# Two passes instead of three in a chunked recurrence: a sigmoid as the first guess, and chunk starts read one chunk back by a matmul

**Trace summary.** One profiled execution on the slowest core, in us unless ns is written; L12 is line 12 of the kernel. 1 busy time (PEld: TensorE's weight loads), 2 busy tenths in 40 slices (PEclk: granted clock), 3 DMA queues, 4 the chain that ended last, 5 costly groups with the idle time before them and its releaser, 6 DMA issues.

```text
span 486.5 us, 7989 instructions
## 1 busy us (share of the span) xinstructions
PE 440.8 (91%) x3287; PEld 174.0 (36%) x3287; DVE 311.3 (64%) x582; ACT 290.7 (60%) x502; POOL 12.9 (3%) x15
## 2 busy tenths in 40 slices
PE   7787899989899998899999999999999889976993
PEld 2333322232244432232344422233443235533592
DVE  2597978899678565698696656976324556134314
ACT  4433787766784674587846756787777563343351
POOL 9100000000000000000000000000000000000000
PEclk9898999999999999999999999999999999997897
DMA  8200270007200000027000000000000000000003
GB/s 304 64 1 3 65 131 1 1 1 146 50 2 3 1 0 1 1 55 141 3 2 1 1 1 2 1 0 2 3 1 1 0 1 1 1 2 1 1 0 88
DMA packets 6388, 13.22 MB, mean 27 GB/s; under 512 B 1488, under 2 KB 3792, under 8 KB 6224
## 3 DMA queue, kind: packets, MB, share of 16 engines
q1 hardware_dynamic: 6352, 12.71, 11.2%
HBM read 9.20 MB, written 3.41 MB: 26 GB/s over the span
## 4 chain that ended last, share of the span: by engine, by line
PE 68%; DVE 19%; ACT 8%; issue 2%; POOL 1%; SPq 0%; DMA 0%; DVEq 0%; ACTq 0%; POOLq 0%
PE O L772 11%; DVE part_max L1216 8%; PE R L820 6%; PE T L757 6%; PE T L737 4%; PE R L737 3%; PE R L929 3%; PE R L757 3%; PE R L669 3%; PE R L661 3%; PE R L890 3%; PE R L917 2%; PE R L904 2%; PE T L640 2%; PE R L851 2%
## 5 line engine op out<-in xcount | busy, mean ns | idle before, releaser
L1070 ACT ACTIVATE probs<-T 128x512 f32<-128x512 f32 x163 | 91.0, 599 | 39.8 <-PE T L757 39.2
L1216 DVE TENSOR_REDUCE part_max<-T 128x1 f32<-128x512 f32 x153 | 98.9, 681 | 23.8 <-PE T L737 23.5
L1216 DVE TENSOR_REDUCE part_max<-R 128x1 f32<-128x512 f32 x103 | 67.4, 681 | 7.4 <-PE R L737 7.0
L772 PE MATMUL O<-probs,VT 128*32 128x512 f32 x512 | 67.8, 603 | 0.0
L1070 ACT ACTIVATE probs<-R 128x512 f32<-128x512 f32 x93 | 52.7, 601 | 16.9 <-PE R L757 16.3
L757 PE MATMUL T<-QX,KX 99*128 99x512 bf16 x163 | 54.6, 382 | 3.0 <-DVE part_max L1216 2.2
L737 PE MATMUL T<-KX,QX 96*128 96x512 bf16 x153 | 52.2, 386 | 3.2 <-DVE part_max L1216 1.5
L737 PE MATMUL R<-KX,QX 96*128 96x512 bf16 x103 | 35.5, 384 | 1.3 <-DVE part_max L1216 0.7
L757 PE MATMUL R<-QX,KX 99*128 99x512 bf16 x93 | 32.0, 383 | 1.9 <-DVE qk_rest L1195 0.9
L820 PE MATMUL R<-xp,abd 128*128 128x512 f32 x64 | 30.2, 599 | 0.2 <-DVE xp L1182 0.2
L757 PEld LDWEIGHTS T<-QX,KX 99*128 99x128 bf16 x163 | 14.5, 97 | 40.6 <-DVE part_max L1216 15.9
(11 more groups left out here) (230 smaller groups left out, 618.0 us busy)
## 6 DMA issues: line engine op xcount, KB each, us to landing
qk_scratch<-qk_part SPq DMA_DIRECT2D x12, 192.0 KB, 3.0
zs<-early SPq DMA_DIRECT2D x1, 2048.0 KB, 8.5
QX<-qk_scratch SPq DMA_DIRECT2D x6, 256.0 KB, 5.4
KX<-qk_scratch SPq DMA_DIRECT2D x6, 256.0 KB, 5.5
result<-probs SPq DMA_DIRECT2D x2, 512.0 KB, 5.2
s_rest<-rest SPq DMA_DIRECT2D x1, 946.0 KB, 11.4
X<-x SPq DMA_DIRECT2D x2, 384.0 KB, 12.8
QX<-qk_scratch SPq DMA_DIRECT2D x6, 128.0 KB, 5.4
```

What stands on the lines that cost most here:

```text
L772: last = mm(O[h * HP:(h + 1) * HP, :], VT[b % 2][:, j, h, :], probs[:, u % 2, h, :], start=(j == 0), stop=(j == KT - 1))
L1070: A(probs[:, u % 2, h, :], ring["scores", b, u, h], ACT.Exp, scale=HD ** -0.5).then_inc(g["exp_done"], 1)
L1216: nc.vector.tensor_reduce(part_max[:, row, kh:kh + 1], ring["max_piece", b, half, i], AX_X, ALU.max).then_inc(g["max_red"], 1)
```

**Starting point.**

| what | us |
|---|---|
| median of 3 runs (lowest to highest) | 485.3 (481.92 to 486.17) |
| the profiled execution, its span | 488.32, 486.5 |
| busy: TensorE, VectorE, ScalarE | 440.8, 311.3, 290.7 |
| first matmul of the recurrence starts | 458.5 |
| passes one, two and three begin | 458.5, 461.7, 470.3 |
| last sigmoid ends, store is issued | 478.06, 478.74 |
| mean granted TensorE clock | 0.973 |

**Task.**

```python
def _L1_ffn_ref(x, W, V, gamma, beta):
    Wx = jnp.einsum('bti,hi->bth', x, W)
    flat = Wx.reshape(B * T, H)
    mean = jnp.mean(flat, axis=0)
    var = jnp.var(flat, axis=0)
    Wx = ((flat - mean) * jax.lax.rsqrt(var + BN_EPS) * gamma + beta).reshape(B, T, H)
    Vt = V.T
    def step(yt, wx_t):
        yt = jax.nn.sigmoid(wx_t + yt @ Vt)
        return (yt, yt)
    y0 = jnp.zeros((B, H), dtype=Wx.dtype)
    _, ys = jax.lax.scan(step, y0, jnp.swapaxes(Wx, 0, 1))
    return jnp.swapaxes(ys, 0, 1)
...
    t = t + _L1_ffn_ref(_ln_t(t), L1_ffn_W, L1_ffn_V, L1_ffn_gamma, L1_ffn_beta)
```

**Change tried.** The two-step first pass goes. ScalarE first takes one sigmoid of the not yet scaled last inputs (`wx` of step 7), with the batch norm's scale and shift as the activation's operands, once for each runner. Then two passes of eight steps run. Step 0 of each pass has no `y0`: `v_rec` is multiplied with the `ys` of step 7, read one chunk to the left, a second matmul with `v_cross` (V in the corner that takes the first half of the sequence to the second, zeros elsewhere; GpSimd writes it once, early) fills the first chunk's column, and the identity matmul comes last. The matmul and copies that move the starts to `y0` stay once, now in the last pass behind step 0, for the check at the end. VectorE scales `wx` in four pieces, the last behind the first guess.

```diff
-FIRSTS = (6, 0, 0)
-WARM = sum(L - first for first in FIRSTS[:-1])
+PASSES = 2
+WARM = 1 + (PASSES - 1) * L
+NORM_CUTS = (0, 1, 3, L - 1, L)
...
+        v_cross = t["unit_tokens"]
...
-            gram_mm gram_sum gram_share ydiff_m pre_mm y_done ends_mm y0_moved y0_done ydiff_a ydiff_b
+            cross_zero cross_done gram_mm gram_sum gram_share ydiff_m pre_mm y_done ends_mm y0_moved y0_done ydiff_a ydiff_b
...
             nc.gpsimd.memset(xp[:], 0.0)
-            nc.gpsimd.memset(xbd16[:], 0.0)
-            nc.gpsimd.memset(y0[:], 0.5).then_inc(g["pool_fills"], 1)
+            nc.gpsimd.memset(xbd16[:], 0.0).then_inc(g["pool_fills"], 1)
             for i in range(2):
                 pool.wait_ge(g["pool_fills"], 6 + i)
                 nc.gpsimd.memset(KX[i][KQ:KQ + PARTS, :, :, :], 1.0).then_inc(g["pool_fills"], 1)
+            pool.wait_ge(g["pool_fills"], 8)
+            pool.wait_ge(g["unit_sel_done"], 1)
+            nc.gpsimd.memset(v_cross, 0.0).then_inc(g["cross_zero"], 1)
+            pool.wait_ge(g["cross_zero"], 1)
+            nc.gpsimd.tensor_copy(v_cross[half_rows(0), half_rows(1)], t["v_rec"][half_rows(0), half_rows(0)]).then_inc(g["cross_done"], 1)
 
...
             keep_clock(10, ones16, O[:, :])
-            pe.wait_ge(g["bn_done"], 1)
-
-
-
-            def rnn_step(step, first, i, done, at):
-
-                n = at + (step - first) * RUNNERS + i
+
+            def rnn_step(step, i, done, n):
+
                 bank = rnn_bank(step, i)
-                prev = ys[:, step - 1] if step > first else y0
-
+                prev = ys[:, step - 1] if step else y0
                 mm(bank, t["ident"], wx[:, step, i * BR:(i + 1) * BR, :], start=True, stop=False)
-                if step > first:
-                    pe.wait_ge(done, n - RUNNERS + 1)
+                if n is not None:
+                    pe.wait_ge(done, n)
                 return mm(bank, t["v_rec"], prev[:, i * BR:(i + 1) * BR, :], start=False, stop=True)
 
-            at = 0
-            for ps, first in enumerate(FIRSTS):
-                if ps:
-                    pe.wait_ge(g["y0_done"], ps)
-                if ps == 1:
-                    pe.wait_ge(g["bn_done"], 2)
-                for step in range(first, L):
+            def rnn_start(i, n):
+
+                bank, ends = rnn_bank(0, i), ys[:, L - 1, i * BR:(i + 1) * BR, :]
+                pe.wait_ge(g["y_done"], n)
+                mm(bank[:, :, 1:CH], t["v_rec"], ends[:, :, 0:CH - 1], start=True, stop=False)
+                mm(bank[:, :, 0], v_cross, ends[:, :, CH - 1], start=False, stop=False)
+                return mm(bank, t["ident"], wx[:, 0, i * BR:(i + 1) * BR, :], start=False, stop=True)
+
+            pe.wait_ge(g["cross_done"], 1)
+            for ps in range(PASSES):
+                for step in range(L):
+                    if ps == 0 and step in NORM_CUTS:
+                        pe.wait_ge(g["bn_done"], NORM_CUTS.index(step) + 1)
                     for i in range(RUNNERS):
-                        rnn_step(step, first, i, g["y_done"], at).then_inc(g["pre_mm"], 1)
-                at += (L - first) * RUNNERS
-                pe.wait_ge(g["y_done"], at)
-                mm(R[:, 0, 0:B], t["shift_half"], ys[:, L - 1, :, CH - 1], start=True, stop=True).then_inc(g["ends_mm"], 1)
+                        n = (ps * L + step) * RUNNERS + i + 1
+                        last = rnn_step(step, i, g["y_done"], n) if step else rnn_start(i, n)
+                        last.then_inc(g["pre_mm"], 1)
+                    if ps and step == 0:
+                        mm(R[:, 0, 0:B], t["shift_half"], ys[:, L - 1, :, CH - 1], start=True, stop=True).then_inc(g["ends_mm"], 1)
+            pe.wait_ge(g["y_done"], (1 + PASSES * L) * RUNNERS)
+            pe.wait_ge(g["y0_done"], 1)
+            mm(R[:, 0, 0:B], t["shift_half"], ys[:, L - 1, :, CH - 1], start=True, stop=True).then_inc(g["ends_mm"], 1)
             pe.wait_ge(g["ydiff_b"], 1)
...
                         for runner in range(RUNNERS):
-                            rnn_step(step, 0, runner, g["xy_done"], i * (L * RUNNERS)).then_inc(g["xpre_mm"], 1)
+                            n = i * (L * RUNNERS) + (step - 1) * RUNNERS + runner + 1 if step else None
+                            rnn_step(step, runner, g["xy_done"], n).then_inc(g["xpre_mm"], 1)
                     pe.wait_ge(g["xy_done"], i * (L * RUNNERS) + L * RUNNERS)
...
 
-            order = [(step, i) for first in FIRSTS for step in range(first, L) for i in range(RUNNERS)]
-            for n, (step, i) in enumerate(order):
-                act.wait_ge(g["pre_mm"], n + 1)
-                states(step, i).then_inc(g["y_done"], 1)
+            act.wait_ge(g["bn_b"], 1)
+            for i in range(RUNNERS):
+                cols = slice(i * BR, (i + 1) * BR)
+                A(ys[:, L - 1, cols, :], wx[:, L - 1, cols, :], ACT.Sigmoid, scale=stat[:, 9:10], bias=stat[:, 10:11]).then_inc(g["y_done"], 1)
+            for ps in range(PASSES):
+                for step in range(L):
+                    if ps and step == L - 1:
+                        act.wait_ge(g["y0_done"], 1)
+                    for i in range(RUNNERS):
+                        act.wait_ge(g["pre_mm"], (ps * L + step) * RUNNERS + i + 1)
+                        states(step, i).then_inc(g["y_done"], 1)
             act.wait_ge(g["flag_b"], 1)
...
             dve.wait_ge(g["bn_b"], 1)
-            for steps in (wx[:, FIRSTS[0]:, :, :], wx[:, 0:FIRSTS[0], :, :]):
-                flat = steps.rearrange("p s b c -> p (s b c)")
+            for first, end in zip(NORM_CUTS, NORM_CUTS[1:]):
+                if end == L:
+                    dve.wait_ge(g["y_done"], RUNNERS)
+                flat = wx[:, first:end, :, :].rearrange("p s b c -> p (s b c)")
                 TS(flat, flat, stat[:, 9:10], stat[:, 10:11], ALU.mult, ALU.add).then_inc(g["bn_done"], 1)
...
             TS(stat[:, 14:15], stat[:, 11:12], 1.0 / GRAM_LIMIT, None, ALU.mult).then_inc(g["gram_share"], 1)
-            for ps in range(1, len(FIRSTS)):
-                dve.wait_ge(g["ends_mm"], ps)
-                new_starts(y0, g["y0_done"])
+            dve.wait_ge(g["ends_mm"], 1)
+            new_starts(y0, g["y0_done"])
             for step in range(L):
                 dve.wait_ge(g["y_done"], (WARM + step + 1) * RUNNERS)
                 last = result(step)
             last.then_inc(g["res_done"], 1)
 
-            dve.wait_ge(g["ends_mm"], len(FIRSTS))
+            dve.wait_ge(g["ends_mm"], 2)
             new_starts(y0n, g["y0_moved"])
```

**After the run.** Change in run time: -1.2%.

| | before | changed |
|---|---|---|
| median of 6 runs each (lowest to highest), us | 486.68 (481.92 to 491.06) | 479.14 (477.85 to 487.12) |
| ratio in this comparison | | 0.9879, 95% interval 0.9837 to 0.9920 |
| the profiled execution, its span, us | 488.32, 486.5 | 478.60, 476.8 |
| mean granted TensorE clock in it | 0.973 | 0.993 |
| the sigmoid's table load starts at | 457.39 | 450.26 |

The ratios leave out runs in a slower state, more than 1.5% above the fastest of their kernel, and so aren't quotients of the medians. This one is 5.9 us of 486.7, about twice the forecast of 2.8 us. The two profiled executions differ by 9.7 us in span, and the table says where: 7.13 us before the table load, where TensorE, VectorE and ScalarE do the same work in both kernels, and 2.59 us in the recurrence.

The account below looks back on a forecast made before the run. TensorE was taken to bound the last 28 us, its matmuls running slot by slot. Removed 4.75 us minus added 1.91 us gives net 2.8 us: 485.3 becomes 482.5 us, range 479.3 to 485.3.

Parts of the forecast that it names:

- The removed terms: In the last 28 us: the two-step first pass, 1.79 us, and both handovers, 2.96 us, go; together 4.75 us.
- a first pass of two steps: Start of the recurrence: removing its 8 slots on TensorE saves 1.79 us.
- two handovers between passes: From a pass's last load to the next's first: 1.48 us beyond the slot each; removing both saves 2.96 us.
- The added terms: In the last 28 us: waiting for the guess, extra matmuls and a boundary stall cost 1.91 us together.
- first matmul waits for the guess: After the sigmoid's table load: one sigmoid of 0.28 us comes first; load at 459.03 instead of 458.45, costing 0.58 us.
- four matmuls by the cross matrix: The four extra matmuls by `v_cross` cost at most a slot each, 0.89 us.
- the matmul of the ends, inside the pass: This matmul, which now stands inside the pass, costs 0.22 us.
- stall at the boundary between passes: At step 0, no identity matmul ahead fills the wait for the sigmoid: one slot, 0.22 us.
- The feared loop: Check at the end: if one channel misses 2^-18, 128 more passes run, about 1,580 us; unlikely, slower by over 1% 0.04.

**Why the forecast of the mechanism was right and the first measurement was twice as large.**

**The main cause.** The change shortens the recurrence by 2.6 us, and no other part of it was found to move the time. From the sigmoid's table load to the last sigmoid the kernel before takes 20.67 us (20.74 with the GpSimd work added to it) and the changed one 18.08 and 18.09 us in two profiles; what lies behind keeps its length (8.44 and 8.46 us). Straight lines of time against mean granted TensorE clock, through 18 runs of the changed kernel and 23 of the one before, give 483.0 against 485.8 us at a clock of 0.98, 2.8 us less. The forecast was 2.8 us, from 485.3 to 482.5 us.

**The removed terms were right.** The forecast took away a first pass of two steps, 8 matmul slots of 0.223 us, and two handovers between passes of 1.48 us beyond the slot, 4.75 us in all. A slot is the time from one matmul's weight load to the next. In the changed kernel the passes are chains of full slots (33 in 7.37 us, 34 in 7.59 us), and at the one boundary left it is 0.41 us from load to load, where it was 1.70.

**The added terms, one of them mis-sized.**

| term | forecast, us | measured, us |
|---|---|---|
| first matmul waits for the guess | 0.58 | 0.84 (1.90 - 1.06) |
| four matmuls by the cross matrix, 2 columns each | 0.89 | 4 slots, 0.89 |
| the matmul of the ends, inside the pass | 0.22 | 1 slot, 0.22 |
| stall at the boundary between passes | 0.22 | 0.19 (0.41 - 0.22) |
| sum | 1.91 | 2.14 |

The forecast priced the guess at 0.28 us, by a sigmoid of the same shape in the steps. That one has a constant scale and bias and reads PSUM; the guess takes both from a column of `stat`, and reads its input from SBUF. The groups of ScalarE instructions of the changed kernel (line, engine, operation, count, busy time, mean ns of one, idle time before), the first two from 450 to 469 us, the others from its layer norms:

```profile
L1157 ACT ACTIVATE probs<-T 128x128 f32<-128x128 f32 x24 | 6.7, 278 | 5.7 <-PE T L994 3.7 <-PE T L1002 2.1
...
L1162 ACT ACTIVATE probs<-wx,stat 128x128 f32<-128x128 f32 x2 | 0.9, 486 | 0.0
```

```profile
L1045 ACT ACTIVATE ln_l<-T,eps 128x128 f32<-128x128 f32 x1 | 0.4, 368 | 1.0 <-PE T L675 1.0
...
L1047 ACT ACTIVATE ln_r<-ln_l 128x128 f32<-128x128 f32 x1 | 0.3, 309 | 0.0
```

486 against 278 ns is 0.21 us of the 0.26 us missed. The other two lines say where the 0.21 us come from: from PSUM with the bias from a column (`eps`) an activation of this shape takes 368 ns, 90 more than with constants, and from SBUF with constants 309 ns, 31 more. An estimate from these is 278 + 2 x 90 + 31 = 489 ns for the guess; so most of it is the two columns, and little is SBUF. These two lines are a logarithm and an exponential, but a square, a copy and the sigmoid of this shape, all from PSUM with constants, take 277 to 278 ns alike, and at 384 columns the same two steps are 90 and 32 ns (491, 581 and 523 ns). The kernel before has the same two layer-norm instructions, at 367 and 309 ns, so its trace already held the price. The Trainium skill, ScalarE: Activation LUTs, "What ACT_TABLE_LOAD costs", gives 186 ns + 0.833 ns for each element of a partition, and some 93 ns more for each operand that is read from a column. For 128 elements and two such operands an estimate by that page is 479 ns; the trace has 486.

**Both parts count.** With the guess alone (starts still moved by a matmul and two copies) the recurrence took 19.49 us, 1.18 less than before, in the profile that had the full clock there; in another, with the clock at 0.50 in the first pass, it took 21.11 us. With the handover by matmul alone it took 19.34 us in two profiles, 1.33 less. Together that is 2.51 of the 2.59 us. The straight lines show less for the parts, 0.8 and 0.7 us, and why stays open. Of the handover's 1.48 us beyond the slot a stall of 0.19 us is left, and two slots by the cross matrix are added; a rival view, that all of the gain lies in the guess that replaces the two steps, is out.

**Why the first comparison showed 5.9 us.** With six runs each its ratio was 0.9879 (0.9837 to 0.9920). The same kernel in 12 more runs against 23 of the one before gave 0.9943 (0.9899 to 0.9987), 2.8 us of 485.5 and 482.5 us on the scale of the 485.3 us of the start. The difference is TensorE's granted clock. In the profile the changed kernel reaches the sigmoid's table load 7.13 us earlier than the kernel before: it is 1.6 us ahead at the ScalarE table load near 127 us, 3.2 us ahead at 436.3 us, and the last 3.9 us come in the stretch shown here. In stretches of the trace of the kernel before (stretch, us, busy times with counts, granted clock, DMA share, GB/s) the clock falls to half ahead of the recurrence:

```profile
440.00:443.00 3.00, 1.33 (x4) 0.30 (x2) 1.29 (x2) 1.52 (x4) 0.00 (x0) 1.00 0.00 0
443.00:446.00 3.00, 2.27 (x15) 1.20 (x19) 0.63 (x2) 0.57 (x2) 0.00 (x0) 0.54 0.00 0
446.00:449.00 3.00, 1.53 (x26) 1.13 (x22) 1.76 (x5) 0.00 (x0) 0.00 (x0) 0.50 0.01 3
449.00:451.00 2.00, 2.00 (x6) 0.89 (x7) 0.00 (x0) 0.28 (x1) 0.00 (x0) 0.50 0.00 0
```

and the stretch of the changed kernel's first profile with the same work doesn't:

```profile
436.00:439.00 3.00, 1.82 (x4) 0.59 (x4) 1.53 (x3) 1.55 (x3) 0.00 (x0) 1.00 0.00 0
439.00:442.00 3.00, 1.48 (x26) 0.94 (x30) 0.56 (x2) 1.34 (x3) 0.00 (x0) 1.00 0.00 0
442.00:445.00 3.00, 1.53 (x26) 0.92 (x16) 1.81 (x5) 0.28 (x1) 0.00 (x0) 1.00 0.01 3
```

The first 3.2 us go with a lower clock too: in the kernel before it was 0.93 over the first 50 us and 0.83 from 410 to 420 us, against 1.00 in both in the changed kernel's first profile.

In the stretches shown TensorE is thinly busy in both kernels (1.33 of 3 us before, 1.82 and 1.48 of 3 in the changed one), and whether the clock falls differs from run to run; that the thin work is what gives it the occasion is a reading of these rows, which no run tested. With one program, the kernel with the handover by matmul alone, the start of the table load lay at 458.81 us in one profile and at 450.89 in another, clocks 0.971 and 0.992. The 23 runs of the kernel before on one chip have mean clocks from 0.966 to 0.994 and times from 481.4 to 493.2 us, about 3.9 us for each 0.01. Of the first six runs of the changed kernel four had 0.990 or more (the others 0.979 and 0.969), and the other twelve average 0.979, as the kernel before does (0.979 over 46 runs). That the change itself moves the clock is thus not shown; with a standard deviation of 0.007 to 0.008 from run to run, a small effect is not excluded either. The part of the change that acts ahead of the recurrence, the GpSimd work (but for one memset that the change drops), gave a ratio of 0.9985 (0.9944 to 1.0026) when put alone into the kernel before. The Trainium skill, TensorE: Matmul & The Clock Gate, "What's actually happening", says that the watch which sets the clock is free-running and isn't reset when a kernel starts, so that the same kernel gets more or fewer slow matmuls in each run, and that the clock is either full or half. The traces agree: 1.00 and 0.50 are the levels in these stretches (0.54 is the mean of one in which it changed), and one program gives both.

**What the forecast lacked.** It named the spread of the runs as most of its range, but gave only a chance of 0.12 to a gain of over 1%, and the first comparison fell there. On the scale of the 485.3 us it is 479.4 us, just inside the forecast's lower bound of 479.3: that it lies so far below 482.5, and still inside, is luck of the clock. The profile page of the kernel before had said that this was an execution with some of its clock lost, 488.3 us at 0.973 and slices at 8 and 7. At 3.9 us for 0.01 a comparison of a few runs can be off by as much as the whole effect, on either side. That belongs in the sum as a term of its own.

**The feared loop didn't run.** The other side of the forecast was that the last pass's starts, now nine updates deep, miss the tolerance of 2^-18 and set off 128 more passes of 8.6 us, which would put the kernel at about 1,580 us. None of the 18 runs of the changed kernel was over 487.3 us; with these inputs the two passes suffice.

**What to carry to other kernels.**

Where a chain of dependent small matmuls is run in passes, a handover by a matmul and copies can cost more than a step: here 1.48 us beyond the slot, where a step of four matmuls takes 0.89. When the next pass reads its starts straight from the last states with shifted columns, 0.19 us beyond the slot and two more slots (0.45 us) are left. Count slots, not columns, for what is added: a float32 matmul of 2 columns took the same 0.22 us as one of 128. Price an activation by one with the same kind of operands, and not by shape alone. And where a gain is under 1%, read it from the stage in two traces and compare runs at equal granted clock; here the ratio of six runs each was off by 3.1 us, more than the gain.

**What the runs showed of the hardware that was not expected.**

- The mean granted clock of one and the same program, the kernel before, went from 0.966 to 0.994 between runs, and that moved the time by 11.8 us (481.4 to 493.2), four times what the change brings.
- The same idle time doesn't have the same effect twice. In the kernel with the guess alone the first pass follows a gap in TensorE's work: with TensorE busy 1.06 of 2.5 us ahead of it the pass ran its first steps at 0.50 in one profile, and with 0.58 of 2 us busy it began at 1.00 in another of the same program.
- A float32 matmul of 2 columns by 128 x 128 weights holds TensorE's queue as long as one of 128 columns, 0.22 us.
- In an activation of 128 x 128 float32, a bias read from a column costs 90 ns (368 against 278 ns from PSUM), and a source in SBUF instead of PSUM 31 ns (309 against 278 ns).
